# Group sums folded in the loop, x stored by ScalarE, another order of first loads, and GpSimd's low parts of neighbouring pairs merged

**Trace summary.** One profiled execution on the slowest core, in us unless ns is written; L12 is line 12 of the kernel. 1 busy time (PEld: TensorE's weight loads), 2 busy tenths in 40 slices (PEclk: granted clock), 3 DMA queues, 4 the chain that ended last, 5 costly groups with the idle time before them and its releaser, 6 DMA issues.

```text
span 2091.9 us, 33730 instructions
## 1 busy us (share of the span) xinstructions
PE 2003.9 (96%) x7256; PEld 1350.5 (65%) x7256; DVE 1968.2 (94%) x1818; ACT 1577.4 (75%) x2274; POOL 1932.4 (92%) x1036
## 2 busy tenths in 40 slices
PE   0399999999999999999999999999999999999999
PEld 0266666666666666666666666666666666666665
DVE  2399999999999999999999999999999999999996
ACT  1388778778777777877877877777787787778874
POOL 7399999999999999999999999999999999888882
PEclk9899999999999999999999999999999999999999
DMA  2577767777676676776767767677676776766660
GB/s 64 139 174 172 178 157 179 167 171 177 158 179 169 168 178 157 180 170 167 173 163 177 173 164 177 162 174 177 159 178 164 172 177 157 178 158 171 170 161 1
DMA packets 235824, 339.43 MB, mean 162 GB/s; under 512 B 46063, under 2 KB 79215, under 8 KB 235666
## 3 DMA queue, kind: packets, MB, share of 16 engines
q1 hardware_dynamic: 227602, 330.74, 64.5%
q0 software_dynamic: 8192, 8.40, 2.3%
HBM read 322.18 MB, written 16.78 MB: 162 GB/s over the span
## 4 chain that ended last, share of the span: by engine, by line
PE 82%; POOL 7%; issue 4%; DVE 3%; ACT 1%; DMA 1%; SPq 1%; DVEq 0%; ACTq 0%; POOLq 0%
PE out L667 18%; PE out L691 18%; PE out L682 17%; PE out L684 17%; PE out L698 9%; POOL low L307 3%; POOL emb L311 3%; PE out L673 1%; DVE full L540 1%; SPq L244 1%; ACT high L412 1%; DVE prod L525 1%; PE base L658 1%; DVE emb L573 1%; DVE full_ps L543 0%
## 5 line engine op out<-in xcount | busy, mean ns | idle before, releaser
L307 POOL TENSOR_TENSOR low<-full,high 128x1024 fp32r<-128x1024 f32 x640 | 1523.4, 2396 | 44.7 <-ACT high L412 36.6
L540 DVE TENSOR_TENSOR full<-hid,feat 128x1024 f32<-128x1024 f32 x640 | 768.0, 1217 | 6.3 <-ACT hid L428 1.8
L682 PE MATMUL out<-high,w_high 128*128 128x512 f32 x1792 | 761.7, 425 | 4.2 <-ACT high L412 4.2
L412 ACT ACTIVATE high<-full 128x1024 fp32r<-128x1024 f32 x640 | 664.9, 1048 | 115.6 <-DVE full L540 112.8
L684 PE MATMUL out<-high,w_low 128*128 128x512 f32 x1792 | 708.9, 396 | 0.0
L691 PE MATMUL out<-low,w_high 128*128 128x512 f32 x1792 | 619.7, 427 | 1.9 <-POOL low L307 1.8
L667 PE MATMUL out<-prod,w_sb 128*128 128x512 f32 x1024 | 484.3, 596 | 16.3 <-DVE prod L525 16.3
L691 PEld LDWEIGHTS out<-low,w_high 128*128 128x128 f32 x1792 | 334.2, 189 | 170.9 <-issue 60.1
L682 PEld LDWEIGHTS out<-high,w_high 128*128 128x128 f32 x1792 | 338.1, 189 | 111.2 <-issue 18.0
L684 PEld LDWEIGHTS out<-high,w_low 128*128 128x128 f32 x1792 | 337.3, 188 | 105.2 <-issue 30.6
L525 DVE TENSOR_TENSOR prod<-base,feat 128x1024 f32<-128x1024 f32 x256 | 310.9, 1215 | 52.2 <-ACT base L405 52.2
(11 more groups left out here) (79 smaller groups left out, 825.5 us busy)
## 6 DMA issues: line engine op xcount, KB each, us to landing
feat<-features_by_row SPq DMA_DIRECT2D x2304, 128.0 KB, 3.1
features_by_row<-turned_x SPq DMA_DIRECT2D x256, 64.0 KB
far_x<-features_by_row SPq DMA_DIRECT2D x128, 64.0 KB
emb<-in_tbl_dram,ids_now POOLq DMA_INDIRECT x224
full<-in_w_dram SPq DMA_DIRECT2D x1, 1024.0 KB, 7.2
emb<-in_tbl_dram,ids_sb POOLq DMA_INDIRECT x32
emb<-in_wt_dram SPq DMA_DIRECT2D x1, 512.0 KB, 5.8
w_sb<-in_w_fwd_dram SPq DMA_DIRECT2D x1, 256.0 KB
```

Of the source, the lines that this page charges most:

```text
L307: nc.gpsimd.tensor_tensor(low[:, j, :, :], full[:, BY_POOL.index(i), :, :], high[:, j, :, :].bitcast(fp32), op=ALU.subtract).then_inc(low_ ...
L412: nc.scalar.activation(high[:, j, :, :], src, ACT.Copy).then_inc(high_ready, 1)
L540: nc.vector.tensor_tensor(full[:, n, :, :], hidden, partners, op=ALU.mult).then_inc(full_ready, 1)
L682: nc.tensor.matmul(out1[par][:, :], w1_high[:, j, half, :], high[:, j, half, :], start=(i == 0 and half == 0), stop=False)
```

**Timings so far.**

| what | us |
|---|---|
| time, median of 3 runs (2093.04 to 2093.45) | 2093.15 |
| the profiled execution: its own time | 2093.69 |
| its span | 2091.9 |
| TensorE busy (matmul) | 2003.9 (96%) |
| VectorE busy | 1968.2 (94%) |
| GpSimd busy | 1932.4 (92%) |
| ScalarE busy | 1577.4 (75%) |
| chain that ended last: TensorE's share | 82% |

**Task.**

```python
e = stack([tbl_f[ids[:, f]] for f in range(32)], axis=1)       # 1024 x 32 x 64
def cin_layer(h, x0, W, b):
    z = einsum('bhd,bmd->bhmd', h, x0).reshape(b, H * M, d)
    return relu(einsum('bcd,oc->bod', z, W) + b)
out0 = cin_layer(e, e, W0, b0)                                 # 128 rows
out1 = cin_layer(out0[:, :64], e, W1, b1)                      # 128 rows
z = sum(concat([out0[:, 64:], out1], axis=1), axis=-1)         # over the 64 dimensions
h = relu(concat([z, dense]) @ W_top1 + b_top1)
h = relu(h @ W_top2 + b_top2)
y = h @ W_top3
```

**Modification.** Four things. (1) VectorE folds each group's sums over the dimensions inside the loop, into tiles of their own; the first block of a group writes the sums instead of adding to a cleared tile, and the weights of the tower get tiles of their own and are loaded and split at the start. (2) At the start SyncE issues the loads of block 0 in another order, with the load for the far product after the first two parts, and the far rows are interleaved (the weights' rows too). (3) ScalarE issues the two stores of each x block, after its high part of pair 5 in the loop. (4) GpSimd makes its low parts as pair 0, pairs 2 and 3 together, and pairs 5 and 6 together.

```diff
+            sp.dma_start(wt2_sb[:, :], wt2.rearrange("p i j -> p (i j)")).then_inc(wt2_loaded, 16)
+            sp.dma_start(top_a[0:HID, :], dense).then_inc(top_loaded, 16)
...
-            for t in range(2):
-                store_x(t, t)
-                sp.wait_ge(x_stored, 32 * (t + 1))
-                for part in range(len(LOADS)):
-                    load_features(t, part)
+            sp.wait_ge(x_stored, 32)
+            load_features(0, 0)
+            load_features(0, 1)
+            sp.wait_ge(x_stored, 64)
             load_far(0)
-            store_x(2, 2)
-            sp.wait_ge(x_stored, 96)
-            store_x(3, 3)
+            for part in range(2, len(LOADS)):
+                load_features(0, part)
+            for part in range(len(LOADS)):
+                load_features(1, part)
...
-            def low_part(t, i):
-                j = SPLIT.index(i)
-                wait(pool, high_ready, NSP * t + j + 1)
-                wait(pool, split_used, NSP * (t - 1) + j + 1)
-                nc.gpsimd.tensor_tensor(low[:, j, :, :], full[:, BY_POOL.index(i), :, :],
-                                        high[:, j, :, :].bitcast(fp32), op=ALU.subtract).then_inc(low_by_pool, 1)
+            def low_part(t, pairs):
+                j, n, k = SPLIT.index(pairs[0]), BY_POOL.index(pairs[0]), len(pairs)
+                wait(pool, high_ready, NSP * t + j + k)
+                wait(pool, split_used, NSP * (t - 1) + j + k)
+                nc.gpsimd.tensor_tensor(low[:, j:j + k, :, :], full[:, n:n + k, :, :],
+                                        high[:, j:j + k, :, :].bitcast(fp32), op=ALU.subtract)\
+                    .then_inc(low_by_pool, k)
...
-                    for n, i in enumerate(BY_POOL):
+                    for n, pairs in enumerate(((0,), (2, 3), (5, 6))):
...
+            def store_x(t, slot):
+                wait(act, x_copied, t + 1)
+                wait(act, x_stored, 32 * t)
+                for copy in range(2):
+                    dst = bass.AP(scratch, (2 * slot + copy) * F * N, [[P, P], [1, P]])
+                    nc.scalar.dma_start(dst, turned_x[:, slot % 2, :]).then_inc(x_stored, 16)
...
                 if not (known(t) and t >= T - 4):
-                    copy_x(t + 4, par)
+                    copy_x(t + 4, s)
                 round_pair(t, 5)
+                if not (known(t) and t >= T - 4):
+                    store_x(t + 4, s)
                 if not (known(t) and t == T - 1):
                     relu0(t + 1)
                 round_pair(t, 6)
...
+            def fold1(g):
+                wait(dve, pooled1, BPG * (g + 1))
+                nc.vector.tensor_reduce(top_b[:, bass.ds(g * P, P)], over_dimensions(acc1, slice(0, P)),
+                                        axis=AX.X, op=ALU.add).then_inc(folded1, 1)
...
                 product1(t, par, 0)
+                if c == BPG - 1:
+                    fold0(g)
...
                 product1(t, par, 4)
+                if c == 0 and not (known(t) and t == 0):
+                    fold1(g - 1)
...
-            fold(acc1, slice(0, P), top_b, 0, folded1)
-            fold(acc0, slice(HID, P), top_a, 0, folded0)
-            pool1(T - 1, 1)
-            dve.wait_ge(pooled1, T)
-            fold(acc1, slice(0, P), top_b, 1, folded1)
-            fold(acc0, slice(HID, P), top_a, 1, folded0)
+            pool1(T - 1, 1, None)
+            fold1(G - 1)
```

More of the change, by code:

```diff
@@ L88, in cin_tower_program @@
         low = sb("low", [P, NSP, 2, N], fp32r)
-        acc0 = sb("acc0", [P, G * N])
-        acc1 = sb("acc1", [P, G * N])
+        acc0 = sb("acc0", [P, N])
+        acc1 = sb("acc1", [P, N])
+        top_a = sb("top_a", [P, B])
+        top_b = sb("top_b", [P, B])
+        wt1a_sb = sb("wt1a_sb", [P, J1 * P])
+        wt1b_sb = sb("wt1b_sb", [P, J1 * P])
+        wt2_sb = sb("wt2_sb", [P, J1 * J2 * P])
+        wt2_high = sb("wt2_high", [P, J1 * J2 * P], fp32r)
+        wt2_low = sb("wt2_low", [P, J1 * J2 * P], fp32r)
         w0r_sb = prod0[:, 0, 0, :].rearrange("p (k m) -> p k m", m=P)
         w1_sb = full[:, 0:2, :, :].rearrange("p i a n -> p (i a n)").rearrange("p (k m) -> p k m", m=P)
[L96 to L102, removed]
         feat_flat = feat[:, :, :, :].rearrange("p a r n -> p (a r n)")
@@ L108, in cin_tower_program @@
         h1_low = low[:, :, :, :].rearrange("p s t n -> p (s t) n")
-        wt2_high = w1_high[:, :, :, :].rearrange("p s t m -> p (s t m)")[:, 0:J1 * J2 * P]
-        wt2_low = w1_low[:, :, :, :].rearrange("p s t m -> p (s t m)")[:, 0:J1 * J2 * P]
         out0 = ps("out0", [P, N])
@@ L137, in cin_tower_program @@
         ones_set = sem("ones_set")
-        acc_cleared = sem("acc_cleared")
-        acc_biased = sem("acc_biased")
         top_loaded = sem("top_loaded")
+        wt2_loaded = sem("wt2_loaded")
         staged = sem("staged")
@@ L223, in _ @@
             sp.dma_start(wt3_sb[:, :], wt3).then_inc(top_loaded, 16)
[L226 to L230, removed]
+            sp.dma_start(wt2_sb[:, :], wt2.rearrange("p i j -> p (i j)")).then_inc(wt2_loaded, 16)
+            sp.dma_start(top_a[0:HID, :], dense).then_inc(top_loaded, 16)
+            sp.dma_start(wt1a_sb[:, :], wt1a).then_inc(top_loaded, 16)
+            sp.dma_start(wt1b_sb[:, :], wt1b).then_inc(top_loaded, 16)
             def load_features(slot, part):
@@ L249, in load_far @@
                     src = bass.AP(scratch, (2 * slot * F + half * Q // 2) * N,
-                                  [[2 * F * N, 2], [N, Q // 2], [1, N]])
+                                  [[N, Q // 2], [2 * F * N, 2], [1, N]])
                     sp.dma_start(far_x[:, half, :], src).then_inc(far_loaded, 16)
-            for t in range(2):
-                store_x(t, t)
-                sp.wait_ge(x_stored, 32 * (t + 1))
-                for part in range(len(LOADS)):
-                    load_features(t, part)
+            sp.wait_ge(x_stored, 32)
+            load_features(0, 0)
+            load_features(0, 1)
+            sp.wait_ge(x_stored, 64)
             load_far(0)
-            store_x(2, 2)
-            sp.wait_ge(x_stored, 96)
-            store_x(3, 3)
+            for part in range(2, len(LOADS)):
+                load_features(0, part)
+            for part in range(len(LOADS)):
+                load_features(1, part)
             sp.wait_ge(base_ready, 1)
@@ L277, in step @@
                 load_features((s + 2) % 4, 2)
-                if not (known(t) and t >= T - 4):
-                    store_x(t + 4, s)
                 wait_product(sp, t, 6)
@@ L291, in _ @@
             step(T - 3, 1)
[L292 to L296, removed]
             sp.wait_ge(top_act, 2 * J1 + 2 * J2 + 2)
@@ L347, in group @@
                         far_product(t + 1)
-                    for n, i in enumerate(BY_POOL):
-                        if more and c == AHEAD and n == 2:
+                    for n, pairs in enumerate(((0,), (2, 3), (5, 6))):
+                        if more and c == AHEAD and n == 1:
                             wait(pool, gathered, GATHERED * (g + 2))
@@ L353, in group @@
                             wait(pool, ids_picked, g + 2)
-                        low_part(t, i)
+                        low_part(t, pairs)
                         if n == 0 and far_too:
                             far_low(t + 1)
-                        if todo and (n == 2 if c % 2 else n in (0, 2, 3)):
+                        if todo and (n == 1 or c % 2 == 0):
                             f = todo.pop(0)
@@ L387, in stage_block, with copy_x @@
                 nc.scalar.activation(stage[:, par, :, :], src, ACT.Copy).then_inc(staged, 1)
-            def copy_x(t, par):
+            def copy_x(t, slot):
+                par = slot % 2
                 wait(act, x_turned, t + 1)
@@ L443, in _ @@
                     .then_inc(w1_rounded, 1)
-            act.wait_ge(w0_summed, 2)
-            nc.scalar.activation(w0_stack[:, :, :], w0_far_sb[:, 0, :, :], ACT.Copy).then_inc(w0_stack_rounded, 1)
+            act.wait_ge(wt2_loaded, 16)
+            nc.scalar.activation(wt2_high[:, :], wt2_sb[:, :], ACT.Copy).then_inc(wt2_rounded, 1)
             act.wait_ge(b1_loaded, 16)
@@ L451, in _ @@
             copy_x(0, 0)
+            store_x(0, 0)
             copy_x(1, 1)
+            store_x(1, 1)
             stage_block(2, 0)
             stage_block(3, 1)
-            copy_x(2, 0)
-            copy_x(3, 1)
+            copy_x(2, 2)
+            store_x(2, 2)
+            act.wait_ge(w0_summed, 2)
+            nc.scalar.activation(w0_stack[:, :, :], w0_far_sb[:, 0, :, :], ACT.Copy).then_inc(w0_stack_rounded, 1)
+            copy_x(3, 3)
+            copy_base(0, 0)
+            store_x(3, 3)
             stage_block(4, 0)
-            copy_base(0, 0)
             round_far(0)
@@ L461, in _, with step @@
             copy_base(1, 1)
-            def step(t, par):
+            def step(t, s):
+                par = s % 2
                 relu0_swapped(t, 0)
@@ L484, in step @@
```

(93 more changed lines are left out.)

**Outcome.** New time over old: 1.0884, so slower.

| | us |
|---|---|
| before, median of 4 runs | 2093.30 (2093.04 to 2093.94) |
| after, median of 4 runs | 2278.65 (2277.39 to 2278.97) |
| after / before | 1.0884 (1.0865 to 1.0903) |
| span of the profiled execution, before and after | 2091.9 and 2277.1 |

The account below looks back on a forecast made before the run. The prediction took a once-a-step loop through the merged low part of pairs 5 and 6 as the bound, about 17.35 us a step with the store's share: 2093 + 247 - 20 = about 2320 us. It named 2315, range 2235 to 2375.

Parts of the forecast that it names:

- The loop of 16.95 us: TensorE from low 5 to relu0 10.00, relu0 1.15, high 6 1.05, merged low part about 4.6, hand-overs 0.15: 16.95 us a step.
- The store's term: ScalarE, between round 5 and relu0: two x store issues, 0.90 us with 0.34 free, add 0.4 to 0.5 us a step.
- The second merge: GpSimd's low parts: the shorter GpSimd time was to hide in the longer step; no size of its own given.
- The start and the end: Far product near 64 instead of 82.40, -18 us; tail without VectorE's late folds, TensorE's matmuls still to do, -2 us.
- Folds in the loop: VectorE's folds, moved into the loop, were to hide in the longer step, adding no time.
- The other side: VectorE and ScalarE ahead, high 6 early: TensorE at its own pace, about 15.2 us a step, about 2050 us; faster 0.06.

**Why the forecast held, and the step of it that failed.**

**The main cause.** GpSimd's low parts of pairs 5 and 6 (low 5 and low 6: what is left of a pair beside its rounded high part) became one instruction. Put into the kernel before with nothing else of the change, that alone takes it from 2093.43 to 2292.14 us; taken out of the changed kernel alone, it takes that from 2278.65 to 2110.91 us. The saving is small: the merged instruction takes 4.60 us, where two of half the size take 2.39 us each. The price is that it starts at the later of its two inputs and gives both outputs at its end. TensorE takes low 5 before the plain pair and low 6 after it, and high 6 (the high part of pair 6) stands on ScalarE behind relu0 of the next block, which waits for TensorE's far matmul in the same step. So a loop closes once a step: low 5, then 10.0 us of TensorE's order to the far matmul, relu0 and high 6 (2.1 us), the merged instruction (4.6 us), low 5 again. The trace after the change shows turns of 16.92 and 17.10 us, and the step grew from 15.36 to 16.99 us in the mean. Over 127 steps that is +207 us; the start and the end together gave 22 us back.

**The loop of 16.95 us: right.** The forecast said that this loop would set the step, and made it of 10.00 us of TensorE, 1.15 for relu0, 1.05 for high 6, about 4.6 for the merged instruction and 0.15 for hand-overs. One turn of the trace after has 10.01 from low 5 to relu0, 2.12 to the end of high 6, 0.13 to GpSimd's start, 4.61 for the instruction and 0.05 to TensorE, 16.92 in all.

**The store's term: wrong.** The forecast added 0.4 to 0.5 us a step, because ScalarE's issue of a block's two x stores, priced at 0.90 us, stands between round 5 (the high part of pair 5) and relu0 with only 0.34 us free. It took the issue as time of the engine. The trace shows the issue (0.84 us) starting 0.21 us after round 5 began and ending with it, and relu0 then waiting another 0.72 us for TensorE. With the loop's stores put back on SyncE the kernel took 2276.15 us instead of 2278.65, with overlapping intervals. The term is zero within the measurement; it was 50 us of the forecast's sum (126 steps at 17.35 us and not 16.95). The Trainium skill, "Advanced Engine Details and Errata", section "Sequencer Loop", says that a sequencer pushes an engine's instruction into a queue and goes on to the next. By that rule an issue runs under the work queued ahead of it, and the trace agrees (0.84 us under an activation of 1.05 us).

**The size of the sum.** The forecast's sum was 2320 us, 2093 and 247 for the loop less 20 for the start and the end, and it named 2315. The steps cost 207 us, and the start and the end gave 21.75. Without the store's term the same sum is 2093 and 126 times 1.56 (16.95 less 15.39) less 20, about 2270 us, 9 us under the measured time. Most of those 9 us lie in the pace, which is 17.02 us over 126 steps and not 16.95: in the turns of 17.10 us the merged instruction stands behind a gather, and in the one that starts it at 1017.73 this is 0.33 us after high 6 had ended. So the 36 us by which 2315 is too high are nearly all the store's term, in part made up for by the other errors.

**The second merge: not seen.** The forecast let the shorter GpSimd time of both merges (pairs 2 and 3, pairs 5 and 6) hide in the longer step. The merge of pairs 2 and 3 is not a hidden gain but a cost: alone in the kernel before it takes 2121.05 us, 27 us more, because low 2 now waits for high 3: in the step that was read it reached TensorE 0.36 us late, and nearly every second step takes about 15.96 us instead of 15.46. In the changed kernel most of this is covered by the larger loop: both merges together cost 208.6 us (2278.65 less the 2070.03 of the changed kernel with both undone), the merge of 5 and 6 alone in the kernel before 198.7. The turns of 17.10 us go with it: where pairs 5 and 6 alone are merged, the steps of the loop take about 16.9 us throughout.

**The start and the end: right.** Forecast at -18 and -2 us, measured at -20.3 and -1.45. The far product no longer stands behind all of block 0's loads (58.86 for 82.40, where the forecast had about 64); of these 23.5 us 20.3 are left at block 0's plain product. At the end VectorE's late folds are gone, but TensorE has the same matmuls to do.

**Folds in the loop: right.** With both merges undone the changed kernel runs at 15.360 us a step, the kernel before at 15.362, although fifteen of VectorE's sixteen folds, 1.06 to 1.10 us each in the trace after the change, now lie in the loop.

**The other side.** The forecast named one way to a faster kernel, about 2050 us: VectorE and ScalarE run far enough ahead for high 6 to be early. ScalarE can't, as relu0 ahead of it waits for TensorE (0.72 us in the turn that was read). With high 6 moved ahead of relu0 in ScalarE's order and both merges kept, the kernel took 2179.24 us: half of the loss comes back. The other half stays; the trace puts it down to every second step, in which the merged low part of pairs 2 and 3, a gather and the merged low part of pairs 5 and 6 stand in a row on GpSimd behind high 3, and TensorE waits 1.32 us at low 5. The expectation for that run (2050 to 2110 us) missed, as it had only the first loop. No run took the second merge out of that order, so this half is read and not tested.

**What to carry to other kernels.**

Merging two instructions of an engine in the middle of a pipeline makes the first output wait for the last input and the end of both. Before merging, follow the loop that runs through the merged instruction once a step: if its length, with the longer instruction in it, is more than the step, the difference is paid in every step, however much work of the engine is saved. Put the consumer's order beside the merge: here one consumer takes the second output 3.2 us after the first (988.37 and 991.60 us in the trace after), and a third engine makes the second input only after a wait for that consumer.

**What the runs showed of the hardware.**

The issue of two DMAs by ScalarE (0.84 us) ran under an activation that ScalarE was executing, and moving 124 pairs of such issues to SyncE changed the time by 2.5 us, within the intervals. On GpSimd the subtraction of 128x2048 took 4604 ns in the mean and that of 128x1024 2394 ns, so a merge saves 184 ns, and less where the two stand back to back (two of 128x1024 took 4.75 us together in the trace before). The Trainium skill, "GPSIMD Engine Reference", section "Elementwise — side-by-side cycle accounting", has 4497 ns for a fp32 tensor_tensor add of 2048 elements; the subtraction of 2048 elements here took 2% more.
